# Staging the local-attention loop of a two-layer transformer kernel: transposes one iteration later, PV two iterations later

### Which function is being tuned?

```python
WINDOW, HEADS, DIM_HEAD = 512, 8, 64
def local_attention(q, k, v):
    b, h, n, d = q.shape
    w = n // WINDOW
    bq = q.reshape(b, h, w, WINDOW, d) * QK_SCALE
    bk = k.reshape(b, h, w, WINDOW, d)
    bv = v.reshape(b, h, w, WINDOW, d)
    bk, bv = (look_around(bk), look_around(bv))   # the window before, and its own
    sim = jnp.einsum('bhwid,bhwjd->bhwij', bq, bk)
    mask = (i < j) | (i > j + WINDOW) | (j == -1)
    sim = jnp.where(mask, -jnp.finfo(sim.dtype).max, sim)
    attn = jax.nn.softmax(sim, axis=-1)
    out = jnp.einsum('bhwij,bhwjd->bhwid', attn, bv)
    return out.reshape(b, h, n, d)
...
x = x + o @ wo
```

### What does the change do?

The loop over the 32 iterations gets two more steps. In step `it` it emits the scores of iteration `it`, the softmax of `it - 1`, the transposes and the PTB copy of `it - 2`, and the PV matmuls and the OH copy of `it - 3`. Before, softmax, transposes, copy and PV of `it - 1` were all emitted in step `it`. The functions called, their waits and the buffers stay as they are.

```diff
                 sc_tok = {}
-                for it in range(len(its) + 1):
-                    if it < len(its):
+                ptv_tok = {}
+                n_its = len(its)
+                for it in range(n_its + 3):
+                    if it < n_its:
                         sc_tok[it] = emit_scores(it)
-                    if it >= 1:
-                        jt = it - 1
-                        emit_softmax(jt, sc_tok[jt])
-                        emit_tp(jt)
-                        t_ptv = emit_ptv(jt)
-                        emit_pv(jt, t_ptv)
+                    if 1 <= it <= n_its:
+                        emit_softmax(it - 1, sc_tok[it - 1])
+                    if 2 <= it <= n_its + 1:
+                        emit_tp(it - 2)
+                        ptv_tok[it - 2] = emit_ptv(it - 2)
+                    if 3 <= it <= n_its + 2:
+                        emit_pv(it - 3, ptv_tok[it - 3])
                 t_oh = p.tok("v")
```

### What did one profiled run look like?

How to read it: one execution, slowest core, us unless ns; L and a number is a source line. 1 busy time by engine, 2 the same in 40 slices (tenths; PEclk the granted TensorE clock), 3 DMA queues, 4 the chain that set the end, 5 groups by cost and what they waited for, 6 DMA issues and landing times.

```text
span 6324.8 us, 43440 instructions; the slowest of 8 cores (6270.3 to 6324.8 us)
## 1 busy us (share of the span) xinstructions
PE 2897.3 (46%) x12752; PEld 1346.8 (21%) x12752; DVE 2142.3 (34%) x4613; ACT 1037.6 (16%) x1989; POOL 110.2 (2%) x62
## 2 busy tenths in 40 slices
PE   3322333224354443533766654354444443776642
PEld 2222222111111111111322221111111111332211
DVE  3766666632222222221333212222222222233324
ACT  0222222111202112021111101202112021111100
POOL 0000000000000000000000000000000000000000
PEclk9666666556555565655887776565555655888765
DMA  5000000031010000102600030010100104400022
GB/s 85 1 0 0 1 1 1 28 89 28 1 40 0 24 17 1 40 0 43 101 27 27 27 78 0 0 40 1 40 0 1 40 1 84 86 5 22 27 67 80
DMA packets 92664, 182.16 MB, mean 29 GB/s; under 512 B 2064, under 2 KB 20752, under 8 KB 92304
## 3 DMA queue, kind: packets, MB, share of 16 engines
q1 hardware_dynamic: 62256, 118.07, 6.1%
q0 software_dynamic: 30176, 61.32, 6.0%
HBM read 177.78 MB, written 54.53 MB: 37 GB/s over the span
## 4 chain that ended last, share of the span: by engine, by line
PE 36%; DVE 30%; ACT 11%; issue 10%; DMA 8%; another core or an unknown queue 2%; DVEq 2%; POOL 1%; ACTq 0%; SPq 0%; POOLq 0%
PE pb_l L1547 5%; PE pa_l L1034 5%; PE pa_l L1291 3%; ACT PRB_l L1203 3%; PE bsa_l L1257 3%; ACT PTB_l L1242 3%; DMA YBF<-ysp 3%; PE pbf_l L1229 3%; DVE RRF L1191 3%; PE pba_l L1497 3%; PE pbg_l L1511 2%; PE pb_l L1511 2%; PE pb_l L1497 2%; DMA ysp<-YBF 2%; ACT PRB_l L1207 2%
## 5 line engine op out<-in xcount | busy, mean ns | idle before, releaser
L1229 PE MATMUL pbf_l<-CBF,PRB_l 128*128 128x128 bf16 x1280 | 177.1, 302 | 841.9 <-DVE PRB_l L1220 841.9
L1547 PE MATMUL pb_l<-HACT_l,W2P_l 128*128 128x512 bf16 x1408 | 319.8, 390 | 42.9 <-DVE YBF L1563 29.5
L1269 DVE CAST OH_l<-bsa_l 64x128 bf16<-64x128 f32 x256 | 72.4, 283 | 771.6 <-PE bsa_l L1257 771.6
L1203 ACT ACTIVATE PRB_l<-pa_l,RRF 128x512 bf16<-128x512 f32 x256 | 175.9, 687 | 948.9 <-DVE RRF L1199 948.9
L1257 PE MATMUL bsa_l<-PTB_l,VR_l 128*64 128x128 bf16 x1280 | 182.3, 308 | 302.6 <-ACT PTB_l L1242 302.6
L1229 PEld LDWEIGHTS pbf_l<-CBF,PRB_l 128*128 128x128 bf16 x1280 | 116.2, 131 | 882.6 <-issue 882.6
L1242 ACT ACTIVATE PTB_l<-pbf_l 128x640 bf16<-128x640 bf16 x256 | 180.0, 703 | 578.4 <-PE pbf_l L1229 578.4
L1497 PE MATMUL pba_l<-HB_l,W1I_l 128*128 128x512 bf16 x704 | 179.3, 401 | 154.5 <-DVE HB_l L1474 154.5
L634 PE MATMUL pb<-XKk,WR 128*128 128x256 bf16 x512 | 73.9, 318 | 383.7 <-DVE XKk L625 383.7
L1291 PE MATMUL pa_l<-OH_l,WOF_l 64*128 64x512 bf16 x512 | 220.9, 626 | 31.9 <-DVE YBF L1305 27.1
L1009 PE MATMUL pa_l<-WQKV_l,HQ_l 128*128 128x512 bf16 x256 | 70.7, 445 | 310.7 <-DVE YLC L1000 164.4
(11 more groups left out here) (223 smaller groups left out, 4487.3 us busy)
## 6 DMA issues: line engine op xcount, KB each, us to landing
YBF<-ysp SPq DMA_DIRECT2D x16, 2048.0 KB, 11.7
ysp<-YBF SPq DMA_DIRECT2D x16, 2048.0 KB, 7.2
W1I_l<-w1i POOLq DMA_DIRECT2D x10, 2048.0 KB, 54.7
W2P_l<-w2p POOLq DMA_DIRECT2D x10, 1024.0 KB, 91.6
ysp<-KF SPq DMA_DIRECT2D x8, 1024.0 KB, 4.4
RT_l<-rot SPq DMA_DIRECT2D x8, 1024.0 KB, 13.9
YF<-ysp SPq DMA_DIRECT2D x4, 2048.0 KB, 11.6
out<-OT SPq DMA_DIRECT2D x16, 512.0 KB, 2.7
```

Of the source, the lines that this page charges most:

```text
L1203: return e.activation(PRB[:, par, 0:512], sA[:, 0:512], AF.Exp, bias=nm, accum_out=s1c)
L1229: return e.transpose(PBF2[par][:, kk * 128:kk * 128 + 128], PRB[:, par, kk * 128:kk * 128 + 128], cbf("ident"))
L1547: return e.matmul(PB_[oc4][:], W2P[:, j, oc * 128:oc * 128 + 128], HACT[:, j, :], start=(j == 0), stop=(j == NJ - 1))
```

### How fast was the old version?

| | |
|---|---|
| time before, median of 3 runs | 6343.67 us (6327.03 to 6346.91) |
| profiled execution, its own time | 6326.38 us |
| span of the profile (slowest core) | 6324.8 us (cores: 6270.3 to 6324.8) |
| busy: PE, DVE, ACT | 2897.3 us (46%), 2142.3 us (34%), 1037.6 us (16%) |
| mean granted TensorE clock of the cores | 0.636 to 0.640 of full speed |

### What was expected?

The prediction took VectorE's chain, with its wait for the exponentials, to bound the loop at some 4.35 us a step. Saving 747 us less 15 and 12 us nets 720 us, from 6343.67 to about 5620 us; predicted 5615 us, range 5530 to 5690.

### Did it help?

Run time went down by 11.5%.

| | before | after |
|---|---|---|
| time, median | 6340.18 us (6321.46 to 6382.11, 10 runs) | 5600.44 us (5589.84 to 5667.52, 9 runs) |
| ratio | | 0.8853, 95% interval 0.8816 to 0.889 |
| span of the profile | 6324.8 us | 5592.4 us |
| idle time of VectorE before the OH copies | 771.6 us | 45.2 us |
| one step of the loop | 7.30 us | 4.41 us |

The times and ratios leave out executions in which the cores of one die ran over 1% longer at a lower granted clock: 5751.03 us of the changed kernel, and 5696.16 and 5745.56 us with only the copy moved.

The account below looks back on a forecast made before the run.

Parts of the forecast that it names:

- VectorE's wait ahead of the OH copy: Attention loop: VectorE idles 2.99 us per iteration during transposes, PTB copy and PV; 771.6 us over 256 iterations.
- VectorE's chain with the exponentials: Attention loop after the change: VectorE's softmax work, including its wait for ScalarE's exponentials, 3.93 us, sets the step.
- 31 of 32 waits in each block: VectorE before the OH copies, 8 blocks: these waits go, saving 771.6 x 31/32 = 747 us.
- 15 us of gaps: Loop steps after the change: 248 gaps of 0.06 us come back as cost.
- 12 us of drain: End of each of 8 blocks: a drain two matmul groups longer costs 1.5 us per block.
- about 4.35 us: Loop step after the change: 3.93 us chain, 0.28 us OH copy and gaps of about 0.05 us.
- nearly a step of slack: Loop: TensorE needs 2.9 us and ScalarE 1.9 us per step, results wanted nearly a step later.
- a ring: Loop's in-order queues: a full 2.9 us TensorE pass stays in every step, about 6380 us; slower had chance 0.02.
- a higher clock in the projection: Output projection, 512 matmuls taking 220.9 us: clock expected to stay 0.50; if raised, up to 100 us more saved.

### Why was the prediction right?

**The main cause.** The prediction said that VectorE's wait ahead of the OH copy would go, and that VectorE's chain with the exponentials would then set the step. Both are what the runs show. Before, VectorE stood still for 3.0 us in each of 256 iterations (771.6 us), since the OH copy at the head of its queue needed transposes, a PTB copy and PV that had not begun when the scaling ended. The next softmax, whose scores were long in PSUM, was behind that copy: in one iteration the scores were done by 2135.52 us and their first reduction began at 2141.86.

```profile
2135.23 0.29 PE L1174 MATMUL pa_l<-MSK_l,CBF 128*128 128x128 bf16 x1
...
2141.86 0.69 DVE L1191 TENSOR_REDUCE RRF<-pa_l 128x1 f32<-128x512 f32 x1
```

With the change these waits went from 771.6 us to 45.2 us, 726.4 of the 732.4 us by which the span fell. The last 6 us are small changes of either sign in VectorE's other waits, none over 6.1 us. The run that moved only this copy behind the next softmax, with every other engine in the order of before, reached the same 4.41 us step, 5624.73 us and 0.8851 of the time of before (0.8805 to 0.8896); the whole change has 0.8853. So the wait of VectorE at this copy is the cause, and the staging of transposes and PV is one way to remove it. The Trainium skill, Perfetto Trace Analysis, section "Tensor Engine Instruction (MATMUL, LD_WEIGHTS)", calls the queues of VectorE and ScalarE strictly first in, first out; the trace agrees: VectorE was idle for 2.99 us ahead of the copy at 2141.48, with the scores of the next reduction ready since 2135.52, and with the copy placed behind that softmax the wait went.

**The sum.** The prediction took 31 of 32 waits in each block as saved (747 us), 15 us of gaps and 12 us of drain as given back (the drain is the end of a block, where the last iterations run out), net 720 us, to about 5620 us; it forecast 5615 us. The median fell by 739.7 us, to 5600.44 us; the 20 us between forecast saving and measured saving are less than the spread of the runs (6321.46 to 6382.11 us before). The prediction thus left 771.6 - 720 = 52 us of idle time before the copies, and 45.2 us is what the trace shows. Here two terms were off in opposite ways, so that the closeness is in part luck. The 240 copies that meet a finished PV cost 45.2 - 19.2 = 26.0 us in gaps, where the prediction had 15 us. The 16 waits at the ends of the blocks cost 19.2 us, where it had 24 us of old waits and 12 us of longer drain. The drain is in these lines of the timeline of the changed kernel, where one block ends: its last two copies wait, 1.41 and 1.03 us.

```profile
1689.66 0.28 DVE L1269 CAST OH_l<-bsa_l 64x128 bf16<-64x128 f32 x1 [1.41 <-PE bsa_l L1257]
...
1690.98 0.28 DVE L1269 CAST OH_l<-bsa_l 64x128 bf16<-64x128 f32 x1 [1.03 <-PE bsa_l L1257]
```

Together they are 2.44 us, less than the one wait of 2.99 us that a block's last iteration had before, where the prediction had charged 1.5 us more than that. The step was forecast as about 4.35 us and is 4.41 us: the gaps ahead of and behind the copy are 0.11 and 0.10 us and not about 0.05.

**TensorE and ScalarE have slack.** The prediction said that neither would set the step, and that both have nearly a step of slack before their result is wanted. The first holds, the second was too much: PV ended 2.70 us before its copy was taken, and the PTB copy (1924.01 to 1924.71) 1.38 us before the PV that reads it (1926.09), in a step of 4.41 us. TensorE sat idle for 1.64 us in each step. With the transposes done twice the step stayed 4.41 us and that idle time shrank to 1.11 us.

**The way to no gain.** As the strongest danger the prediction named a ring: the scores wait for the exponentials, PV stands behind those scores and the OH copy behind PV, so that a full TensorE pass of 2.9 us stays in every step, about 6380 us in all. Its first part is there: the scores wait for the exponentials in 240 of the 256 iterations, 400.6 us in all. It costs nothing because TensorE's pass ends well before VectorE wants it. But order within a step decides whether it does: with PV alone moved one step later, behind transposes that wait for the scaling, VectorE waited 1.79 us an iteration and the step was 6.10 us (6059.62 us in all); with everything moved one step later, the PTB copy behind the exponentials made it 0.84 us and 5.14 us (5787.28 us).

**The clock.** It stayed at 0.50 in the loop and in the output projection, as forecast, though TensorE's busy share of the loop rose from 40% to 63%. The up to 100 us that a higher clock in the projection could have given did not come.

**What is left.** VectorE still waits 1.65 us in each step for its own exponentials. With the copy put into that wait, ahead of the reciprocal, the step was 4.03 us and the time 5522.0 us, 0.8681 of before (0.8635 to 0.8727).

### What carries over to other kernels?

Where no engine is full, look for the engine that stands still in front of an instruction while its next independent work is ready behind it; price the wait by its idle time and number, and check that what moves under it fits the slack of the other engines. Delay the consumer in that engine's own queue: moving one copy was worth as much here as restaging three stages. A producer moved later gave only part of the gain where work that waits for the current step stood ahead of it on some engine: steps of 6.10 us (PV behind the transposes) and 5.14 us (the PTB copy behind the exponentials), against 7.30 us before and 4.41 us.

### What did the runs show of the hardware?

Kernels with the same step can differ by some 40 us in the time of their slowest core. Profiled spans: 5592.4 us for the changed kernel, 5633.9 us with only the copy moved, both with steps of 4.41 us. Of these 41.5 us, 40.1 lie in VectorE's waits for the feed-forward matmuls (726.6 and 766.7 us). The mean granted clock of those two cores is 0.656 and 0.650, and the 512-column matmul of the second feed-forward product takes 386 and 392 ns in the mean, those of the first 379 to 401 and 395 to 414 ns.

The feed-forward is not all. With the copy in the wait for the exponentials the slowest core of the profiled execution took 5542.9 us and the fastest 5452.4 us. Of these 90.5 us, 40.5 lie in the same waits (the second product's matmul takes 402 and 388 ns), and 43.5 in VectorE's waits for the DMA that loads YBF (366.8 and 323.3 us). In the changed kernel's own profile the slowest core spends 47.9 us more in those DMA waits than the fastest, of 55.3 us between them. So the step, read in the trace, tells variants apart better than the total.

The output projection keeps TensorE busy for 21.01 of 25.00 us and is granted 0.50 all the while, where a stretch of the V, Q and K projections, with TensorE busy for 21.24 of 30.00 us, was granted 0.83 (its row, of the changed kernel, with the columns used above):

```profile
2350.00:2380.00 30.00, 21.24 (x79) 8.02 (x76) 7.19 (x11) 3.64 (x6) 0.00 (x0) 0.83 0.00 0
```

The matmuls of the output projection contract over 64 rows, those of the other stretch over 128. Whether that is the reason was not tried.
